# First edge stage of a graph network: gathers written out, squared length and softmax division moved into VectorE's sums and products, a zero score column

### What does this kernel compute?

```python
def _fctp(x0, x1, sh1, w00, w11, w01, w10):
    dot = jnp.einsum('eum,em->eu', x1, sh1) / SQ3
    out0 = (x0 @ w00 + dot @ w11) * INV_TP
    out1 = (jnp.einsum('eu,uv->ev', x0, w01)[:, :, None] * sh1[:, None, :] + jnp.einsum('eum,uv->evm', x1, w10)) * INV_TP
    return (out0, out1)
...
    r = edge_vector / (jnp.linalg.norm(edge_vector, axis=-1, keepdims=True) + 1e-12)
    sh1 = SQ3 * r
    s0, s1 = _lin(x0[src], x1[src], ls0, ls1)
    h0, h1 = _fctp(s0, s1, sh1, t1_00, t1_11, t1_01, t1_10)
    h0, h1 = _lin(h0, h1, lh0, lh1)
    sc = jax.nn.leaky_relu(h0) @ lsc * INV_MUL
    full = jnp.concatenate([sc, jnp.zeros((sc.shape[0], 3 * MUL), sc.dtype)], axis=-1)
    act = jax.nn.softmax(full, axis=-1)
    o0, o1 = _fctp(h0, h1, sh1, t2_00, t2_11, t2_01, t2_10)
    tp2_flat = jnp.concatenate([o0, o1.reshape(o1.shape[0], 3 * MUL)], axis=-1)
    msgs = act * tp2_flat
    agg = jax.ops.segment_sum(msgs, dst, num_segments=atom_feature.shape[0])
    return atom_feature + agg
...
x = x + _L0_gnn_ref(_layernorm(x, axis=-1), edge_attr_3, L0_gnn_..., edge_index)
x = x + _L0_ffn_ref(_layernorm(x, axis=-1)[None], L0_ffn_weight, L0_ffn_bias)[0]
x = x + _L1_gnn_ref(_layernorm(x, axis=-1), L1_gnn_..., src, dst)
x = x + _L1_ffn_ref(_layernorm(x, axis=-1)[None], L1_ffn_...)[0]
```

### What does the change do?

GpSimd's gathers are written out in 100 groups with fixed addresses, so the stage buffer, ScalarE's copies into it and GpSimd's small carried add go. The product of 64 gathered columns with the squared length leaves GpSimd: VectorE makes it within its sum, by one scalar_tensor_tensor for each of the four tiles. The division by the softmax sum leaves ScalarE: VectorE makes it within its product, again one instruction for each tile. The score weights get a 65th column of zeros and the opposite sign, so that one reduction gives the negated maximum with zero included, and the exponentials include that of the zero score. ScalarE makes the o1 products of three tiles instead of two, VectorE those of one. Blank lines and lists of names are left out below.

```diff
@@ -25,10 +25,11 @@
 NI = NG // UN
 STEPS = ET + NT - 1
 SB = -(-STEPS // GT)
-UA = 2
+UA = 3
 QUN = 10
 RING = QUN * GT
 T0W = 512
+SC0 = 65
 HEADS = 8
 HD = 32
 A = D + HEADS
@@ -330,8 +331,8 @@
             def _(e):
                 for i, n in enumerate(names):
                     e.dma_start(w[:, i, :], d[n]).then_inc(w_in, 16)
-                e.dma_start(k["LSC2"][0:64, :], d["lsc"]).then_inc(w_in, 16)
-                e.dma_start(k["LSC2"][64:128, :], d["lsc"]).then_inc(w_in, 16)
+                e.dma_start(k["LSC2"][0:64, 0:64], d["lsc"]).then_inc(w_in, 16)
+                e.dma_start(k["LSC2"][64:128, 0:64], d["lsc"]).then_inc(w_in, 16)
                 e.wait_ge(w_in, 14 * 16)
                 e.wait_ge(chain, 2)
                 e.activation(norm[:, :], norm2[:, :], ACT.Sqrt).then_inc(sqrt_ok, 1)
@@ -429,8 +430,9 @@
                 e.tensor_scalar_mul(k["blockww"][0:64, 0:64], ps_o[0:64, 256:320], TP)
                 e.tensor_scalar_mul(k["blockww"][64:128, 64:128], ps_o[64:128, 256:320], TP)
                 e.wait_ge(w_in, 14 * 16)
-                e.tensor_scalar_mul(k["LSC2"][0:64, :], k["LSC2"][0:64, :], C)
-                e.tensor_scalar_mul(k["LSC2"][64:128, :], k["LSC2"][64:128, :], -C).then_inc(ev3, 1)
+                e.memset(k["LSC2"][:, 64:SC0], 0.0)
+                e.tensor_scalar_mul(k["LSC2"][0:64, 0:64], k["LSC2"][0:64, 0:64], -C)
+                e.tensor_scalar_mul(k["LSC2"][64:128, 0:64], k["LSC2"][64:128, 0:64], C).then_inc(ev3, 1)
             @block.tensor
             def _(e):
@@ -606,53 +608,20 @@
                            cols(k["dstep"], blk * GT, GT).unsqueeze(2).to_broadcast([P, GT, P]), ALU.is_equal)
-def gathers(e, scr, carried, staged, landed, table, buffer, stage, used, un=UN, after=lambda g, b: None):
-    e.memset(scr[:, :], 0.0).then_inc(carried, 1)
-    def body(it):
-        for b in range(un):
-            g = it * un + b
-            for sem, count in used(g):
-                wait(e, sem, count)
-            e.wait_ge(staged, g + 1)
-            e.wait_ge(carried, g + 1)
-            e.tensor_tensor(scr[:, 0:1], scr[:, 1:2], scr[:, 1:2], ALU.add).then_inc(carried, 1)
-            for j in range(GT):
-                e.indirect_dma_start(out=buffer(b, j), out_offset=None, in_=table,
-                                     in_offset=bass.IndirectOffsetOnAxis(ap=stage[:, b, j:j + 1], axis=0)
-                                     ).then_inc(landed[b], 16)
-            after(g, b)
-    rolled(e, NG // un, body)
-def stage_sources(e, k, stage, g, b, it, landed, staged):
-    wait(e, landed[b], it * 16 * GT)
-    e.activation(stage[:, b, :], cols(k["src_i"], g * GT, GT), ACT.Copy).then_inc(staged, 1)
 def edges0(nc, d, k):
     with ExitStack() as ctx:
         m = Mem(nc, ctx, "edges0")
         G = m.sb("G", [P, UN, GT, T0W])
-        stage = m.sb("stage", [P, UN, GT], I32)
-        scr = m.sb("scr", [P, 2])
         ring = m.sb("ring", [P, RING, A])
         xm = m.sb("xm", [P, 2, GT, 3, 64])
         xs = m.sb("xs", [P, GT, 64])
         XT = m.sb("XT", [P, 2, GT * P])
         HT = m.sb("HT", [P, 2, GT * P])
-        mx = m.sb("mx", [P, GT])
         nm = m.sb("nm", [P, GT])
-        ex = m.sb("ex", [P, GT, 64])
-        en, zs, z, rz, enr = (m.sb(n, [P, GT]) for n in ("en", "zs", "z", "rz", "enr"))
+        ex = m.sb("ex", [P, GT, SC0])
+        en = ex[:, :, 64]
+        zs, z, rz, enr = (m.sb(n, [P, GT]) for n in ("zs", "z", "rz", "enr"))
         rr = m.sb("rr", [P, GT, 3])
         o0 = m.sb("o0", [P, GT, 64])
         o1 = m.sb("o1", [P, GT, 3, 64])
@@ -665,12 +634,11 @@
         ps_a = [m.ps(f"ps_a{i}", [P, 512]) for i in range(GT)]
         S = m.sem
         landed = [S(f"landed{i}") for i in range(UN)]
...
         acc = k["acc0"]
         four = lambda t: t[:, 0:GT * P].rearrange("p (t c) -> p t c", t=GT)
@@ -685,13 +653,17 @@
                     e.wait_ge(xs_ok, g + 1)
                     e.tensor_tensor(G[:, b, :, 64:128], xs[:, :, :], xm[:, b % 2, :, 2, :], ALU.add).then_inc(xr_ok, 1)
-                    q = G[:, b, :, 448:512]
-                    e.tensor_tensor(q, q, cols(k["s2"], g * GT, GT).unsqueeze(2).to_broadcast([P, GT, 64]), ALU.mult).then_inc(q_ok, 1)
-                gathers(e, scr, scr_ok, staged, landed, d["tab0"], lambda b, j: G[:, b, j, :], stage,
-                        lambda g: [(uv_ok, g - UN + 1), (o0_ok, g - UN + 1), (xt_ps, g - UN + 1)],
-                        after=lambda g, b: None if isinstance(g, int) and g == 0 else direct(g - 1, (b - 1) % UN))
+                for g in range(NG):
+                    b = g % UN
+                    wait(e, uv_ok, g - UN + 1)
+                    wait(e, o0_ok, g - UN + 1)
+                    wait(e, xt_ps, g - UN + 1)
+                    for j in range(GT):
+                        e.indirect_dma_start(out=G[:, b, j, :], out_offset=None, in_=d["tab0"],
+                                             in_offset=bass.IndirectOffsetOnAxis(ap=cols(k["src_i"], g * GT + j, 1), axis=0)
+                                             ).then_inc(landed[b], 16)
+                    if g > 0:
+                        direct(g - 1, (g - 1) % UN)
                 direct(NG - 1, (NG - 1) % UN)
             @block.vector
@@ -710,27 +682,22 @@
                 def largest(g):
                     e.wait_ge(sc_ps, g + 1)
-                    wait(e, nm_ok, g)
-                    sc = ps_s[:, 0:GT * 64].rearrange("p (t c) -> p t c", t=GT)
-                    e.tensor_reduce(mx[:, :], sc, AX.X, ALU.max).then_inc(mx_ok, 1)
-                    e.wait_ge(mx_ok, g + 1)
-                    wait(e, en_ok, g)
                     wait(e, ex_ok, g)
-                    e.tensor_scalar(nm[:, :], mx[:, :], -1.0, 0.0, ALU.mult, ALU.min).then_inc(nm_ok, 1)
+                    sc = ps_s[:, 0:GT * SC0].rearrange("p (t c) -> p t c", t=GT)
+                    e.tensor_reduce(nm[:, :], sc, AX.X, ALU.min).then_inc(nm_ok, 1)
                 def weights(g, between):
-                    e.wait_ge(en_ok, g + 1)
                     e.wait_ge(ex_ok, g + 1)
                     wait(e, rz_ok, g)
-                    e.scalar_tensor_tensor(z[:, :], en[:, :], 192.0, zs[:, :], ALU.mult, ALU.add).then_inc(z_ok, 1)
+                    e.scalar_tensor_tensor(z[:, :], en, 191.0, zs[:, :], ALU.mult, ALU.add).then_inc(z_ok, 1)
                     e.wait_ge(z_ok, g + 1)
                     wait(e, m0_ok, g)
                     e.reciprocal(rz[:, :], z[:, :]).then_inc(rz_ok, 1)
                     e.wait_ge(rz_ok, g + 1)
                     wait(e, uv_ok, g)
                     wait(e, m1_ok, g)
-                    e.tensor_tensor(enr[:, :], en[:, :], rz[:, :], ALU.mult).then_inc(enr_ok, 1)
+                    e.tensor_tensor(enr[:, :], en, rz[:, :], ALU.mult).then_inc(enr_ok, 1)
                     between()
                     e.wait_ge(enr_ok, g + 1)
                     e.tensor_tensor(rr[:, :, :], tiles(k["r"], g * GT, GT),
@@ -742,14 +709,18 @@
                 def scalar_sum(g, b):
                     e.wait_ge(p_ps, g + 1)
-                    e.wait_ge(q_ok, g + 1)
                     wait(e, m0_ok, g)
-                    e.tensor_tensor(o0[:, :, :], four(ps_p)[:, :, 0:64], G[:, b, :, 448:512], ALU.add).then_inc(o0_ok, 1)
+                    for t in range(GT):
+                        x = e.scalar_tensor_tensor(o0[:, t, :], G[:, b, t, 448:512], cols(k["s2"], g * GT + t, 1), four(ps_p)[:, t, 0:64],
+                                                   ALU.mult, ALU.add)
+                    x.then_inc(o0_ok, 1)
                 def scalar_part(g):
                     e.wait_ge(o0_ok, g + 1)
-                    e.wait_ge(w_ok, g + 1)
-                    e.tensor_tensor(tiles(ring, slot_of(g), GT)[:, :, 0:64], o0[:, :, :], ex[:, :, :], ALU.mult).then_inc(m0_ok, 1)
+                    for t in range(GT):
+                        x = e.scalar_tensor_tensor(tiles(ring, slot_of(g), GT)[:, t, 0:64], o0[:, t, :], rz[:, t:t + 1], ex[:, t, 0:64],
+                                                   ALU.mult, ALU.mult)
+                    x.then_inc(m0_ok, 1)
                 def turned(g):
@@ -838,10 +809,9 @@
                     between(0)
                     between(1)
                     e.wait_ge(h_sb, g + 1)
-                    wait(e, mx_ok, g)
                     wait(e, ex_ok, g)
                     for t in range(GT):
-                        x = e.matmul(ps_s[:, t * 64:(t + 1) * 64], HT[:, b % 2, t * P:(t + 1) * P],
+                        x = e.matmul(ps_s[:, t * SC0:(t + 1) * SC0], HT[:, b % 2, t * P:(t + 1) * P],
                                      k["LSC2"][:, :], start=True, stop=True)
                     x.then_inc(sc_ps, 1)
@@ -899,17 +869,9 @@
                     wait(e, z_ok, g)
                     wait(e, enr_ok, g)
                     for t in range(GT):
-                        x = e.activation(ex[:, t, :], ps_s[:, t * 64:(t + 1) * 64], ACT.Exp, bias=nm[:, t:t + 1],
```

(19 more changed lines are left out.)

### What does the profiler show before the change?

One profiled execution on the slowest core, in us unless ns is written; L12 is line 12 of the kernel. 1 busy time (PEld: TensorE's weight loads), 2 busy tenths in 40 slices (PEclk: granted clock), 3 DMA queues, 4 the chain that ended last, 5 costly groups with the idle time before them and its releaser, 6 DMA issues. The chain is left out here.

```text
span 2470.7 us, 35126 instructions
## 1 busy us (share of the span) xinstructions
PE 1739.5 (70%) x7346; PEld 1218.0 (49%) x7347; DVE 1681.1 (68%) x3830; ACT 1082.2 (44%) x3895; POOL 1247.1 (50%) x1369
## 2 busy tenths in 40 slices
PE   2667777777777777457777777777777735059996
PEld 1546656666665565334444444444444414036664
DVE  4638787888888788753578888888888867124332
ACT  0237777777777776220333333333333301023332
POOL 0048787887888884000465555555555320533333
PEclk9558898888888888778889998999999965579998
DMA  2144444444444442015465554445555415233332
GB/s 77 63 129 128 127 136 122 133 136 125 131 135 132 123 124 63 7 63 196 152 172 144 144 145 137 137 136 140 144 144 144 112 53 187 77 114 56 56 55 31
DMA packets 116224, 286.08 MB, mean 116 GB/s; under 512 B 19735, under 2 KB 50870, under 8 KB 115990
## 3 DMA queue, kind: packets, MB, share of 16 engines
q0 software_dynamic: 78368, 236.61, 35.5%
q1 hardware_dynamic: 36630, 48.03, 5.9%
q10 hardware_dynamic: 1120, 0.23, 0.0%
HBM read 244.67 MB, written 41.19 MB: 116 GB/s over the span
## 5 line engine op out<-in xcount | busy, mean ns | idle before, releaser
L1313 POOL DMA_INDIRECT att_G<-vq,k_src_s x424 | 428.2, 1010 | 424.0 <-PE att_ps_a L1474 211.0
L627 POOL DMA_INDIRECT edges_G<-tab,edges_stage x400 | 416.7, 1042 | 118.8 <-issue 109.5
L1474 PE MATMUL att_ps_a<-att_G,k_X 128*128 128x264 f32 x848 | 315.8, 503 | 133.8 <-DVE att_G L1388 73.3
L1474 PEld LDWEIGHTS att_ps_a<-att_G,k_X 128*128 128x128 f32 x848 | 158.8, 226 | 282.2 <-DVE l_acc L1398 160.3
L1398 DVE TENSOR_TENSOR l_acc<-l_acc,att_ps_a 128x264 f32 x424 | 181.2, 427 | 100.7 <-PE att_ps_a L1474 75.1
L1506 ACT ACTIVATE att_hotT<-att_ps_t 128x512 f32<-128x512 f32 x106 | 62.6, 591 | 404.7 <-PE att_ps_t L1431 404.7
L823 PEld LDWEIGHTS edges_ps_a<-edges_ring,edges_hot 128*128 128x128 f32 x848 | 180.6, 216 | 103.3 <-issue 82.1
L823 PE MATMUL edges_ps_a<-edges_ring,edges_hot 128*128 x848 | 227.5, 414 | 4.4 <-DVE l_acc L775 4.4
L831 PE MATMUL edges_ps_x<-k_ident,edges_G 128*128 128x128 f32 x400 | 81.9, 339 | 193.8 <-POOL edges_G L686 193.5
L1439 PE MATMUL att_ps_k<-l_K,att_hotT 128*128 x848 | 211.8, 393 | 4.1 <-DVE att_G L1330 3.7
L775 DVE TENSOR_TENSOR l_acc<-l_acc,edges_ps_a 128x256 f32 x424 | 175.6, 414 | 35.1 <-DVE l_acc L775 17.7
(11 more groups left out here) (347 smaller groups left out, 3716.5 us busy)
## 6 DMA issues: line engine op xcount, KB each, us to landing
k_W<-in_W SPq DMA_DIRECT2D x2, 4096.0 KB, 28.2
xg<-k_zeros POOLq DMA_DIRECT2D x1, 7353.0 KB, 36.6
experts_xg<-xg SPq DMA_DIRECT2D x57, 129.0 KB, 2.1
att_G<-vq,k_src_s POOLq DMA_INDIRECT x424, 3.7
tab<-nodes_row SPq DMA_DIRECT2D x25, 256.0 KB, 2.0
edges_G<-tab,edges_stage POOLq DMA_INDIRECT x400, 3.6
vq<-qkv_row SPq DMA_DIRECT2D x25, 256.0 KB, 2.0
k_X<-in_x SPq DMA_DIRECT2D x1, 3200.0 KB, 12.5
```

The source lines that it names most:

```text
L627: e.indirect_dma_start(out=buffer(b, j), out_offset=None, in_=table, in_offset=bass.IndirectOffsetOnAxis(ap=stage[:, b, j:j + 1], axis=0)) ...
L1313: e.indirect_dma_start(out=G[:, (g % NB) * GT + j, :], out_offset=None, in_=d["vq"], in_offset=bass.IndirectOffsetOnAxis(ap=k["src_s"][:, ...
L1474: e.matmul(ps_a[s % 2][:, 0:A], hot[:, g % 12, j, :], G[:, (g % NB) * GT + j, 0:A], start=True, stop=True).then_inc(sum_ps, 1)
```

### How long did it take before?

| what | value |
|---|---|
| time, median of 3 runs | 2478.17 us (2475.22 to 2483.64) |
| profiled execution: its own time, its span | 2472.39 us, 2470.7 us |
| busy over the span: PE, VectorE, ScalarE, GpSimd | 1739.5, 1681.1, 1082.2, 1247.1 us |
| VectorE busy in 500 to 900 us (edge stage) | 83.96 + 82.19 + 80.65 + 76.65 = 323.45 us |
| GpSimd L684, the first sum, mean of one | 762 ns |
| VectorE L719 (negate and cut the maximum), L752 (weight times o0), L759 (o1 of two tiles), mean of one | 478, 575, 547 ns |
| VectorE L726, the same kind of instruction as the new ones, on 128x4, mean of one | 158 ns |
| granted TensorE clock in 500 to 900 us, by 100 us | 0.88, 0.86, 0.84, 0.81 |

### What happened to the run time?

Run time went down by 0.64%.

The changed kernel takes 2463.43 us (median of 5 runs, 2459.7 to 2463.92) beside 2478.17 us of the kernel before; the ratio is 0.9936 (95% interval 0.9914 to 0.9957), so it is faster by 11 to 21 us, not by the 68 of the prediction. The 400 gathers, first start to last, took 802.3 us before and 791.5 after; over 99.75 groups that is 8.04 and 7.93 us a group.

What follows compares the result with a forecast made beforehand. GpSimd bounds the edge stage at 8.08 us a group, with the buffer loop close behind. Between 6.9 (GpSimd relieved) and 7.65 (the loop), it took 7.4 us a group: 68 us less, 2410 us, range 2372 to 2455.

Steps and rivals of the forecast that it cites:

- The step that failed: VectorE, edge stage: four narrow weighting products replace a wide one of 0.575 us, estimated at 0.22 us each.
- The scalar sum: VectorE, edge stage: four narrow sums replace a wide one of 0.417 us, estimated at 0.22 us each.
- GpSimd's relief: Edge stage: product and carried add leave GpSimd, 1.17 us a group, leaving 6.9; 117 us saved if nothing else came last.
- The second loop: Edge stage: buffer refill waits for ScalarE's o1 products four groups earlier; shortening this loop gives 0.45 us a group, 45 us.
- The other side: Edge stage: narrow VectorE instructions cost as much as wide ones, VectorE bounds at 8.9 us a group, 2560 us; slower 0.08.

### Why was the prediction wrong?

The prediction had the sign right and the size four times too large: 68 us forecast, 11 to 21 measured.

**The main cause.** VectorE became the bound of the edge stage. It is busy for 7.27 us of the 7.96 that a group of four tiles takes, where the prediction had it end near 6.7, below both GpSimd's own work and the loop through the gather buffers. With the weighting and the scalar sum as one wide VectorE instruction each (without the division and the squared length), and all the relief of the other engines kept, the kernel took 2389.82 us, a ratio of 0.9666 to before. So about 67 us of gain went into the narrow VectorE instructions, and the changed kernel kept 16.

**The step that failed.** It is the price of the four narrow weighting products (the scalar outputs times their softmax weights): 0.22 us each was estimated, 0.9 for four, and nothing for what GpSimd does at the same time. Alone they cost just that, 0.87 us. But they read two tensors from SBUF, and beside GpSimd's two sums four of them took up to 1.99 us; the mean was 1.50, so 0.63 us a group were missing from the sum. The rr product (the edge's direction times a softmax weight), which also reads two tensors from SBUF, went from 0.16 to 0.35 us on average: in 12 of 50 groups it ran beside one of GpSimd's sums and took 0.94. That is another 0.19. Together that is 0.82 us, and the measured excess of VectorE over the forecast is 7.27 - 6.7 = 0.57; the rest was hidden in overlaps or made up elsewhere, which no run separates. With the same four weighting products reading their second tensor from PSUM the excess was gone (273 to 282 ns each, whatever GpSimd did) and the kernel took 2412.94 us, a ratio of 0.9747, 47 us less than the changed one. So competition with GpSimd, not narrowness, is what was missing. The Trainium skill, page "SBUF — State Buffer", section "Who interferes with whom", says that a VectorE instruction with two SBUF inputs contends with a GpSimd instruction that reads SBUF; the times of 0.87, 1.2 and 1.97 us agree. The Trainium skill, same page, section "Summary: rules for kernel authors", says that the second of the two to issue is blocked until the first finishes. The trace agrees only in part: beside 0.52 us of one sum the four grew by 0.33 us, and beside 1.57 us of both by 1.1, less than the sums' whole time.

**What the rows before already told.** In the kernel before, the wide weighting product and the negation of the maxima (4 columns) read, with duration min/median/max in ns:

```profile
L752 DVE TENSOR_TENSOR edges_ring<-edges_o,edges_ex x50: 417/504/959, 499.7 to 894.3; 128x256 f32 x50
L719 DVE TENSOR_SCALAR edges_nm<-edges_mx x50: 169/484/795, 501.0 to 895.4; 128x4 f32<-128x4 f32 x50
```

Their means were 575 and 478 ns. The prediction took the first mean as a price and did not ask what a product cut in four would meet. The negation reads only one tensor from SBUF, and it too ended just after GpSimd's product where the two ran side by side:

```profile
508.20 0.61 POOL L689 TENSOR_TENSOR edges_G<-edges_G,l_s 128x256 f32<-128x256 f32 x1
508.35 0.48 DVE L719 TENSOR_SCALAR edges_nm<-edges_mx 128x4 f32<-128x4 f32 x1
```

So two SBUF tensors are not the only sign of such a wait. No run was made on the negation.

**The scalar sum.** Four narrow sums take 0.85 us, as estimated (0.88); they read one tensor from SBUF and one from PSUM, and showed no competition (265 to 278 ns each), also in the 12 of 50 groups in which they ran beside GpSimd's sums.

**GpSimd's relief.** The product with the squared length and the small carried add, 1.17 us a group, did leave GpSimd, but it got 0.89 us a group of waiting for ScalarE's o1 products in return, and a gather instruction went from 1.04 to 1.12 us on average. What the prediction made of the relief, 7.4 us a group, was about right once VectorE was kept out of it: 7.27 with both wide instructions.

**The second loop.** The prediction had a loop close behind GpSimd's own work: a gather buffer is filled again only when ScalarE's o1 products of four groups earlier are done. It was real but not what bounded the changed kernel. With ScalarE making the o1 products of two tiles instead of three, which shortens that loop, the kernel did not gain (2466.52 us, 9 us more by ratio). With the division back on ScalarE and VectorE down to 322 us of 400, the kernel took 2451.59 us, a gain that cannot be told from none, while GpSimd still waited 45.4 us for those products. That this loop comes last there is read from the waits and was not tried alone.

**The other side.** The prediction's counter-case was VectorE as the bound, each narrow instruction costing as much as the wide one it replaces (8.9 us a group; its own terms add up to 8.8). It named the engine that became the bound, but its reason, narrowness, was not the cause: alone a narrow weighting product cost 0.22 us. At 7.27 us VectorE ate most of the gain without turning the sign.

### What carries over to other kernels?

Before work is moved from GpSimd or ScalarE to VectorE, ask of each new VectorE instruction what it reads from SBUF and what GpSimd does at that moment; a mean far above its own minimum, as 575 over 417 ns, is a sign of an instruction that already waits there. A wide instruction cut into several can wait again for each GpSimd instruction that comes between (four weighting products: 1.2 us beside one sum, 1.97 beside two). Here one operand in PSUM took the competition away (1.50 to 0.86 us for four). An engine that seems only to follow has to be summed with such waits before it is put under the bound.

### What did the runs show of the hardware?

By the timeline, the gathers' issue on GpSimd is held up by VectorE, too. In the changed kernel a gather that starts under two wide VectorE products, back to back with all their tensors in SBUF, took twice its 0.95 us, and ended 0.83 us after the second product (608.20 + 1.97 = 610.17 against 608.39 + 0.95 = 609.34, in the timeline of 600 to 618 us):

```profile
607.52 0.95 DVE L680 TENSOR_TENSOR edges_xm<-edges_G,l_r 128x768 f32<-128x768 f32 x1
...
608.20 1.97 POOL L662 DMA_INDIRECT edges_G<-tab,k_src_i  x1 [0.30 <-issue]
...
608.39 0.95 DVE L737 TENSOR_TENSOR edges_ring<-edges_ye,edges_o 128x768 f32 x1
```

The next gather, beside the scalar sums with an operand in PSUM, took 0.95 again. From 500 to 900 us, 50 of the 201 gathers took 1.23 to 2.08 us, and each of them started while one of these two products was running; the others took 0.94 to 0.97, also those that had started before a product. No run here changed this alone, and none tells whether reading the row numbers or writing the transfers is what waits.
